# First attention of a four-layer block: scores in four equal banks, one maximum and one subtraction a tile

## The diff under test

The 16 heads lie four to a bank in four banks; each bank holds 4 x 77 = 308 columns. The scores are four products, with one signal after the last and one wait ahead of the first, for the subtraction of the tile before. VectorE takes one maximum and one subtraction over all four banks. The transposes move from banks 3 to 5 to banks 4 to 6, the output from bank 6 to bank 7.

```diff
-HEADS = [(0, 5), (5, 10), (10, 16)]
...
                 def scores(g, j, first):
                     t = J * g + j
-                    for q, (h0, h1) in enumerate(HEADS):
-                        if not (first and j == 0):
-                            pe.wait_ge(*at(name + "_sub", 3 * t - 2 + q))
-                        mm(bank[q][:, 0:(h1 - h0) * M], src[:, j, :], keys[:, g, h0 * M:h1 * M]
-                           ).then_inc(sem(name + "_sc"), 1)
+                    if not (first and j == 0):
+                        pe.wait_ge(*at(name + "_sub", t))
+                    for q in range(4):
+                        i = mm(bank[q][:, 0:QM], src[:, j, :], keys[:, g, q * QM:(q + 1) * QM])
+                    i.then_inc(sem(name + "_sc"), 1)
...
                 def exps(g, j):
                     t = J * g + j
-                    act.wait_ge(*at(name + "_sub", 3 * t + 3))
+                    act.wait_ge(*at(name + "_sub", t + 1))
...
                 def soft(g, j, first):
                     t = J * g + j
-                    for q, (h0, h1) in enumerate(HEADS):
-                        dve.wait_ge(*at(name + "_sc", 3 * t + q + 1))
-                        dve.tensor_reduce(mx[:, j % 2, h0:h1],
-                                          bank[q][:, 0:(h1 - h0) * M].rearrange("p (h m) -> p h m", m=M),
-                                          AXX, ALU.max).then_inc(sem(name + "_mx"), 1)
+                    src = bank_all[:, 0:4, 0:QM].rearrange("p q (i m) -> p q i m", m=M)
+                    dve.wait_ge(*at(name + "_sc", t + 1))
+                    dve.tensor_reduce(mx[:, j % 2, :].rearrange("p (q i) -> p q i", i=QH), src, AXX, ALU.max
+                                      ).then_inc(sem(name + "_mx"), 1)
                     if not first:
                         dve.wait_ge(*at(name + "_pt", 3 * (t - 3)))
-                    for q, (h0, h1) in enumerate(HEADS):
-                        dve.wait_ge(*at(name + "_mx", 3 * t + q + 1))
-                        dve.tensor_tensor(prb[:, j, h0 * M:h1 * M].rearrange("p (h m) -> p h m", m=M),
-                                          bank[q][:, 0:(h1 - h0) * M].rearrange("p (h m) -> p h m", m=M),
-                                          bc3(mx[:, j % 2, h0:h1], [P, h1 - h0, M], 2),
-                                          ALU.subtract).then_inc(sem(name + "_sub"), 1)
+                    dve.wait_ge(*at(name + "_mx", t + 1))
+                    dve.tensor_tensor(prb[:, j, :].rearrange("p (q i m) -> p q i m", q=4, m=M), src,
+                                      mx[:, j % 2, :].rearrange("p (q i) -> p q i", i=QH).unsqueeze(3).to_broadcast(
+                                          [P, 4, QH, M]), ALU.subtract).then_inc(sem(name + "_sub"), 1)
```

More of the change, by code:

```diff
@@ L57 @@
 SIGNALS |= {"nv": [(s, 2) for s in STAGES]}
-SIGNALS |= {k: [(s, 3 * T) for s in HEADED] + [("a3", G)] for k in ("sc", "sub", "pt")}
+SIGNALS |= {k: [(s, T) for s in HEADED] + [("a3", G)] for k in ("sc", "sub")}
+SIGNALS |= {"pt": [(s, 3 * T) for s in HEADED] + [("a3", G)]}
 SIGNALS |= {"out": [(s, T) for s in HEADED] + [("a2", G), ("a3", G)]}
@@ L63 @@
 SIGNALS |= {"p": [(s, T - 1) for s in HEADED], "last": [(s, 1) for s in HEADED]}
-SIGNALS |= {"mx": [(s, 3 * T) for s in HEADED], "exp": [("a0", T), ("a3", G)],
+SIGNALS |= {"mx": [(s, T) for s in HEADED], "exp": [("a0", T), ("a3", G)],
             "pte": [("a0", 4 * T), ("a3", G)], "xb": [("a0", G), ("a1", G), ("a2", G)],
@@ L715, in turned @@
                         for k in range(4 * q, min(4 * q + 4, NK)):
-                            i = pe.transpose(b4(3 + q)[0:CH[k], k % 4, :], prb[:, j, k * P:k * P + CH[k]], ident[:, :])
+                            i = pe.transpose(b4(4 + q)[0:CH[k], k % 4, :], prb[:, j, k * P:k * P + CH[k]], ident[:, :])
                         i.then_inc(sem(name + "_pt"), 1)
@@ L727, in values @@
                             pe.wait_ge(*at(name + "_pte", 4 * t + {0: 1, 4: 2, 8: 3, 9: 4}[k]))
-                        i = mm(bank[6][:, 0:D], prT[0:CH[k], j % 2, k * P:(k + 1) * P],
+                        i = mm(bank[7][:, 0:D], prT[0:CH[k], j % 2, k * P:(k + 1) * P],
                                vals[0:CH[k], g, k, :], k == 0, k == NK - 1)
@@ L1253, in evac @@
                         if q < 2:
-                            act.activation(prT[:, j % 2, 4 * q * P:(4 * q + 4) * P], bank[3 + q][:, :], ACT.Copy
+                            act.activation(prT[:, j % 2, 4 * q * P:(4 * q + 4) * P], bank[4 + q][:, :], ACT.Copy
                                            ).then_inc(sem(name + "_pte"), 1)
                         else:
-                            act.activation(prT[:, j % 2, 8 * P:9 * P], b4(5)[:, 0, :], ACT.Copy
+                            act.activation(prT[:, j % 2, 8 * P:9 * P], b4(6)[:, 0, :], ACT.Copy
                                            ).then_inc(sem(name + "_pte"), 1)
-                            act.activation(prT[0:CH[9], j % 2, 9 * P:10 * P], b4(5)[0:CH[9], 1, :], ACT.Copy
+                            act.activation(prT[0:CH[9], j % 2, 9 * P:10 * P], b4(6)[0:CH[9], 1, :], ACT.Copy
                                            ).then_inc(sem(name + "_pte"), 1)
                 def group(g, first):
-                    group_buffer(name, g, name + "_sc", 3 * J * g)
+                    group_buffer(name, g, name + "_sc", J * g)
                     for j in range(J):
@@ L1547, in add @@
                         dve.wait_ge(*at(name + "_xb", g + 1))
-                    dve.tensor_tensor(X[:, t, :], bank[6][:, 0:D], X[:, t, :], ALU.add).then_inc(sem(name + "_x"), 1)
+                    dve.tensor_tensor(X[:, t, :], bank[7][:, 0:D], X[:, t, :], ALU.add).then_inc(sem(name + "_x"), 1)
                 def sums(g, j, first):
```

## What the kernel has to compute

```python
def _L0_xattn_ref(x, context, Wq, Wk, Wv, Wo, bo):   # x: (4, 512, 128), context: (4, 77, 128)
    Q = (x @ Wq).reshape(B, N, HEADS, DIM_HEAD)       # 16 heads of 64
    K = (context @ Wk).reshape(B, M, HEADS, DIM_HEAD)
    V = (context @ Wv).reshape(B, M, HEADS, DIM_HEAD)
    scores = jnp.einsum('bqhd,bmhd->bqhm', Q, K) * SCALE
    attn = jax.nn.softmax(scores, axis=-1)
    out = jnp.einsum('bqhm,bmhd->bqhd', attn, V)
    return out.reshape(B, N, D_ATTN) @ Wo + bo
...
x = x + _L0_xattn_ref(_layernorm(x, axis=-1), ctx_1024, ...)
```

## The kernel as it stood

| | |
|---|---|
| time, three runs | median 791.88 us (782.84 to 791.98) |
| profiled execution | 795.49 us, span 793.7 us |
| busy over the span | PE 72%, DVE 53%, ACT 34%, POOL 28% |
| stage a0, from its first maximum to its last subtraction | 62.5 to 149 us |
| busy in 80 to 100 us | PE 19.14, DVE 17.80, ACT 10.11, POOL 8.31 us |
| busy in 100 to 120 us | PE 19.14, DVE 18.27, ACT 8.61, POOL 9.88 us |
| busy in 120 to 140 us | PE 19.14, DVE 18.54, ACT 10.09, POOL 8.20 us |
| granted TensorE clock, 60 to 80, 80 to 140 us | 0.91, 1.00 |

### One profiled run, no edit

How to read it: one execution, slowest core, us unless ns; L and a number is a source line. 1 busy time by engine, 2 the same in 40 slices (tenths; PEclk the granted TensorE clock), 3 DMA queues, 4 the chain that set the end, 5 groups by cost and what they waited for, 6 DMA issues and landing times.

```text
span 793.7 us, 11462 instructions
## 1 busy us (share of the span) xinstructions
PE 570.1 (72%) x3510; PEld 396.9 (50%) x3516; DVE 417.5 (53%) x1062; ACT 270.1 (34%) x586; POOL 219.5 (28%) x220
## 2 busy tenths in 40 slices
PE   7836999926999488886209712059999186899997
PEld 5724778722555332223108612039999164455554
DVE  3217899765688534556401177205554676444443
ACT  5633444434566233331003200026666032121111
POOL 7002454340000400002272542538887202000000
PEclk9959999965899658886557956569999686899999
DMA  7969000060000000004030110130000100000000
GB/s 224 221 178 277 2 0 0 2 212 0 1 1 1 0 0 2 1 1 109 21 92 17 40 53 1 38 96 18 17 20 20 57 0 1 0 1 14 13 14 13
DMA packets 45759, 35.26 MB, mean 44 GB/s; under 512 B 4295, under 2 KB 39467, under 8 KB 45723
## 3 DMA queue, kind: packets, MB, share of 16 engines
q1 hardware_dynamic: 43451, 30.09, 13.6%
q0 software_dynamic: 2272, 4.72, 1.8%
HBM read 22.83 MB, written 11.97 MB: 44 GB/s over the span
## 4 chain that ended last, share of the span: by engine, by line
PE 51%; issue 19%; DVE 11%; POOL 7%; ACT 5%; DMA 5%; SPq 1%; POOLq 0%; ACTq 0%; DVEq 0%
PE bank L596 47%; POOL rows L527 3%; PE bank L716 2%; POOL rstd L476 2%; DVE xr L1474 2%; DVE st L1446 1%; ACT R L1172 1%; PE bank L694 1%; SPq L385 1%; DMA vwd<-R 1%; PE bank L952 1%; DVE X L1781 1%; DMA R<-rows 1%; DMA R<-in_L_xattn_Wk 1%; DVE work L1538 1%
## 5 line engine op out<-in xcount | busy, mean ns | idle before, releaser
L596 PE MATMUL bank<-m2T,work 128*128 128x128 f32 x752 | 103.4, 284 | 6.0 <-ACT accb L1337 4.6
L476 POOL TENSOR_TENSOR rstd<-ve,nhalf 128x4 f32<-128x4 f32 x32 | 33.0, 1066 | 257.4 <-DVE ve L1462 257.4
L596 PEld LDWEIGHTS bank<-m2T,work 128*128 128x128 f32 x752 | 93.4, 196 | 14.3 <-issue 7.9
L596 PEld LDWEIGHTS bank<-R,work 128*128 128x128 f32 (+1 forms) x736 | 82.6, 185 | 19.9 <-issue 14.3
L596 PE MATMUL bank<-R,work 128*128 128x128 f32 (+2 forms) x736 | 89.4, 282 | 3.6 <-ACT work L1259 1.4
L596 PE MATMUL bank<-work,R 103*32 103x512 f32 (+1 forms) x320 | 84.4, 608 | 0.0
L1441 DVE TENSOR_SCALAR m2T<-R 128x512 f32 (+1 forms) x54 | 33.5, 620 | 82.6 <-PE bank L596 81.2
L596 PE MATMUL bank<-work,m1T 128*128 (+2 forms) x432 | 66.1, 298 | 1.3 <-ACT work L1357 1.3
L694 PE MATMUL bank<-ident,xr 128*128 128x128 f32 x96 | 23.1, 405 | 58.7 <-DVE xr L1474 57.6
L1386 ACT ACTIVATE work<-bank,b1T 128x128 f32<-128x128 f32 x184 | 52.5, 369 | 30.4 <-PE bank L596 30.4
L596 PEld LDWEIGHTS bank<-work,m1T 128*128 128x128 f32 x432 | 58.1, 196 | 4.1 <-ACT work L1357 2.1
(11 more groups left out here) (289 smaller groups left out, 942.2 us busy)
## 6 DMA issues: line engine op xcount, KB each, us to landing
R<-in_L_ffn_W SPq DMA_DIRECT2D x2, 2048.0 KB, 8.8
vwd<-R SPq DMA_DIRECT2D x4, 616.0 KB
R<-rows SPq DMA_DIRECT2D x9, 264.0 KB, 3.9
R<-vwd SPq DMA_DIRECT2D x4, 576.0 KB, 5.6
work<-outs SPq DMA_DIRECT2D x8, 256.0 KB, 3.5
R<-in_L_ffn_w SPq DMA_DIRECT2D x3, 512.0 KB, 7.7
rows<-R SPq DMA_DIRECT2D x1, 1518.0 KB, 12.6
rows<-R SPq DMA_DIRECT2D x1, 1056.0 KB, 8.3
```

What stands on the lines that cost most here:

```text
L476: pool.tensor_tensor(rstd[:, J * g:J * (g + 1)], ve[:, J * g:J * (g + 1)], nhalf[:, J * g:J * (g + 1)], ALU.pow).then_inc(sem(name + "_rst ...
L596: return pe.matmul(o, l, r, start=start, stop=stop)
```

## Measured

Change in run time: +2.0%.

The kernel after takes 803.17 us (median of 4 runs, 801.67 to 807.24) against 790.99 us before in the same comparison (782.84 to 791.98). The ratio on record is 1.0195 with a 95% interval of 1.0148 to 1.0242: it is slower, by 12.2 us between the medians; whether by more than 2% the interval leaves open. The profiled execution took 807.24 us, its span is 805.5 us, 11.8 more than that of the trace before.

The account below looks back on a forecast made before the run. The prediction took TensorE to set the pace where the change acts. Changes of batch 2.3 us, end of the stage 0.8 and first batch 2 net summed to +5 us of 791.9, so 797 us, range 786 to 804.

Parts of the forecast that it names:

- What bounds the stage: Inside a batch TensorE sets the pace; some 3.4 us of values and transposes barely cover subtractions ending 0.75 us later.
- The rival: In each of 16 tiles TensorE's cover falls short by 1 us and more: 813 us; slower by over 2%, chance 0.07.
- The saving on VectorE by merging: Maximum and subtraction per tile: about 2.9 us replaces some 3.0, off the path; could pay 0.1 us a tile: 790.
- The three changes of batch: Subtraction, exponential, copy of the queries and scores form a chain there; 0.75 us later at each, 2.3 us in all.
- The first batch: Nothing covers the scores at the start; second tile done near 72.0 us instead of 69.5; 2 us net.
- The end of the stage: Same chain as at the changes of batch, behind the last subtraction: 0.8 us more.
- the wait of the fourth tile: In the first batch the fourth tile waits for transposes anyway, at 77.09, giving some delay back: 2 us net.

## Looking back

### Why the prediction was wrong

The forecast was 797 us, 5 more than before, within 2%; measured are 803.17 us, 12.2 more, ratio 1.0195. The time lies inside the range of 786 to 804, but the move is more than twice the one forecast.

The main cause of the outcome is that one signal a tile puts the products and VectorE's work on them behind each other. Below, the stage is the time from the start of the first copy of the queries to the start of the last statistics. With this handshake alone put into the kernel before, its three banks, maxima and subtractions kept, the kernel took 804.99 us (1.0204, 1.0125 to 1.0282) and the stage 110.67 us, against 110.83 with the whole change and 101.18 before. With only the maxima put back bank by bank into the kernel after, it took 793.05 us and the stage 102.62.

- What bounds the stage, TensorE inside a batch, with VectorE's longer work covered: right. A step from tile to tile takes 5.42 us, it took 5.40. The rival, a stall of 1 us in each tile, did not happen.
- The saving on VectorE by merging, forecast at about 0.1 us a tile and worth nothing: right. Maximum and subtraction take 1.44 us each where three of a kind took 1.50 and 1.56; but VectorE was then idle 10.6 us in 12 tiles ahead of its maxima.
- The three changes of batch: right, 0.86 or 0.87 us each, 0.75 was forecast.
- The first batch: this step failed, by its size. The forecast was 2 us net, with the second tile's products priced at their time at full clock, 2.3 us, and its subtractions done near 72.0 us by the clock of the trace before; measured are 5.24 us for the batch, and 73.7 us for that tile on the same count (60.74 + 12.94). The missing 3 us are the clock: the products of the second and third tile took 3.83 us each, in stretches granted 0.62 and 0.60, after TensorE had waited 3.08 and 3.01 us.
- The end of the stage: this step failed too. Forecast was 0.8 us for a later last subtraction, but every subtraction is already 0.87 us later from the first tile on, so it costs nothing again at the end. The 1.62 us measured there are all in one group of output products, 4.12 us instead of 2.50, from 158.80 us on, with a clock of 0.68 from 160 to 164 us.

That the clock accounts for these is shown by the kernel after with idle TensorE filled by products that nobody reads: the clock stayed at 1.00, 2.98 us came back in the first batch and 1.59 at the end, and the stage took 106.26 us. The Trainium skill, in "TensorE: Matmul & The Clock Gate", Part 1: The HAM clock gate, describes a gate with two levels that activity opens and idleness closes. The traces agree on the levels: the eight instructions took 2.31 us at a granted clock of 1.00, and 3.83 us where it fell to 0.50.

The filled stage is 5.1 us over the kernel before, as much as the sum forecast at full clock, and that is in part luck. The 0.8 us of the end never came; 2.26 us in the first batch, 2.6 at the changes of batch and 0.2 in the steps made up for it. And the kernel before has a low stretch of its own in its first batch, which the filling removed too; the wait of the fourth tile that the forecast let give some of the delay back was in part that low stretch. Ten transposes and the fourth tile's products before, their stretch of the windows, and the same two groups in the filled kernel:

```profile
73.53 2.40 PE L716 MATMUL bank<-ident,work 128*128 128x128 f32 x10 [2.63 <-POOL work L488]
75.72 2.77 PE L596 MATMUL bank<-R,grpque 128*128 128x385 f32 x6
```

```profile
74.00:78.00 4.00, 4.00 (x16) 3.01 (x15) 2.45 (x5) 2.52 (x5) 2.25 (x1) 0.65 0.72 197
```

```profile
77.90 1.31 PE L716 MATMUL bank<-ident,work 128*128 128x128 f32 x10 [1.61 <-POOL work L488]
79.30 2.34 PE L596 MATMUL bank<-R,grpque 128*128 128x308 f32 x8
```

So of the 9.65 us in the stage about 5.1 are the coarse waits and about 4.6 the clock, if the kernel before is taken as it ran. Without its low stretch it would have been up to 1.5 us shorter (2.40 - 1.31 and 2.77 - 2.34, an estimate from these rows); by that count up to 6.6 are the waits, and what the change lost to the clock beyond what the kernel before lost is only some 3.1. No run here measures the kernel before at full clock throughout.

The other 2.8 us of the trace's difference behind the stage stay open. Some of them can be seen as clock again, in the feed-forward part that follows, at about the same distance from the end of the stage; windows of before, then of after:

```profile
213.00:223.00 10.00, 8.31 (x52) 5.44 (x53) 7.51 (x15) 6.18 (x11) 0.00 (x0) 1.00 0.00 1
```

```profile
222.00:232.00 10.00, 9.10 (x38) 5.51 (x38) 5.78 (x11) 3.68 (x7) 0.00 (x0) 0.66 0.00 0
```

But the instructions there are the same, and the time behind the stage does not follow the handshake: 631.8 us before and 634.5 after the change, 629.9 with the coarse handshake alone in the kernel before, 629.7 with the maxima bank by bank, 630.6 with the filling, and 619.6 with all signals bank by bank in four banks. Whether the change shifts this part steadily, or the trace caught it so, no run here tells apart.

### What to carry to other kernels

Before merging the signals and instructions of several banks into one, look whether the consumer's first piece runs under the producer's last: what is saved is a few hundredths of a microsecond an instruction; what is lost, wherever nothing else covers it, was here 0.86 us at each change of batch and 1.8 us a tile at the start (5.35 us from tile to tile with the filling, 3.53 before). Look at those places apart from the steady state, which here told nothing (5.40 and 5.42 us). A delay that is already in every tile is not added once more at the end. And where a change makes TensorE wait for some microseconds, price the products behind the wait at the low clock as well, as a second case of the sum.

### What the runs showed of the hardware

The clock fell after waits of TensorE of 3.08 and 3.01 us, and not at once: in the second tile's products after the change it was 1.00 in the last microsecond of the wait (65.30 to 66.30), 0.85 in the next one and 0.50 in the two after that:

```profile
65.30:66.30 1.00, 0.01 (x1) 0.01 (x1) 0.94 (x1) 0.03 (x1) 0.00 (x0) 1.00 1.04 385
66.30:67.30 1.00, 1.00 (x3) 0.73 (x4) 0.00 (x0) 1.00 (x1) 0.00 (x0) 0.85 1.05 391
67.30:68.30 1.00, 1.00 (x3) 0.68 (x2) 0.00 (x0) 0.20 (x1) 0.00 (x0) 0.50 1.05 389
```

The length of the wait alone does not decide: with the maxima bank by bank it fell behind a wait of 2.05 us in the first batch (products of 4.00 us), and with the coarse handshake in the kernel before it did not fall behind one of 2.38 us at the end of the stage (2.50 us). In the kernel with four maxima and four subtractions even the first tile's products took 3.92 us, behind a wait of 1.44 us that in the other kernels left them at 2.31.

A maximum takes 476 ns over 308 columns, 560 over 385, 640 over 462 and 1442 over 1232: from 385 to 1232 that is 1.04 ns a column, with some 160 ns beside it. Most of that overlaps with the instruction ahead, as three subtractions of 550, 550 and 629 ns take 1.56 us from first start to last end; one of 1232 columns takes 1.44, so merging the subtractions saved 0.12 us a tile and not the 0.29 that the sum of the durations suggests. The Trainium skill, in "VectorE: DVE Perf Modes", the section on the TRN2 errata, gives 120 + FD/Accel cycles at 0.96 GHz for an operation from PSUM to SBUF, FD being the columns and Accel the multiplier of a perf mode. With none, the traces agree with its slope (1.04 ns), and their fixed part, 160 ns, is longer than its 125 ns; the measurement decides.
